# Interact in high and low parts one round sooner, and project in three fp32r passes

## What was changed

Tiles 0 to 2 get the form of interact that tile 3 had. ScalarE copies the main part of Z into fp32r (`high_main`), VectorE copies its last block (`high_x`) and subtracts to form the low part (`split_z`), all in the first round of the next tile; TensorE does three fp32r passes in place of one float32 matmul. Project of rounds 0 to 14 takes three fp32r passes too: ScalarE's copy of the mixed fields `u` is the high part, VectorE subtracts to form the low part (`split_u`), and a buffer of `p_u` is free only after that. Round 15 keeps the float32 project. In the rounds behind the loop, the result product of tiles 0 and 1 goes ahead of round 14's transposes, interact is spread anew and its low pass stands behind round 15's transposes, `out_stats` and `out_scale` of tile 2 move forward on VectorE, a gram and `turn_z` move forward on TensorE, and the last merge is done in two parts.

```diff
@@ -55,6 +55,7 @@
 
 
 ALL_GROUPS = (0, GROUPS // 2)
+EARLY, LATE = (0, GROUPS // 2 - CG), (GROUPS // 2 - CG, GROUPS // 2)
 MOVE_X = 2 * CG * ITEM
 FIRST = 4
 Z_PARTS = (range(0, 3), range(3, KX))
...
@@ -172,7 +177,7 @@
         p_y = ctx.enter_context(nc.psum_tensor("p_y", [P, 2, 512], F32))
         last_o, last_t, last_z = (p_tr, p_eg), p_u[0], p_gr
         last_h1 = [p_y[:, 0, :], p_y[:, 1, :]]
-        first_y, middle_y, last_y = p_u[0], p_o, p_tr
+        first_y, middle_y, last_y = p_eg, p_o, p_tr
         dense_banks = [p_u[0][:, :], p_u[1][:, :], p_y[:, 0, :], p_y[:, 1, :]]
 
         ids_in, ws_in, wsi_in, x_in, w1_in, bias_in, wl_in, mlp_in = (
...
@@ -341,14 +346,14 @@
             def fields(q):
                 k, c = divmod(q, CHUNKS)
                 pe.wait_ge(e_scaled, q + 1)
-                wait(pe, u_copied, q - 1)
+                wait(pe, u_split, q - 1)
                 for s in chunk_pairs(c):
                     lo, hi = touched(s)
                     at = 2 * (k * PAIRS + s)
                     for bk in range(lo // CB, hi // CB + 1):
                         b0, b1_ = max(lo, bk * CB), min(hi, bk * CB + CB - 1)
                         if bk > c:
-                            wait(pe, u_copied, q)
+                            wait(pe, u_split, q)
                         last = pe.matmul(
                             p_u[bk % 2][:, (b0 - bk * CB) * PROJ:(b1_ + 1 - bk * CB) * PROJ],
                             e[:, at:at + 2, :].rearrange("p h d -> p (h d)"),
...
@@ -369,10 +374,21 @@
                     pe.matmul(y_bank(q, h), bias_l[r, :], bias_r[r, :, :].rearrange("p b j -> p (b j)"),
                               start=True, stop=False, skip_group_check=True)
                 pe.wait_ge(u_copied, q + 1)
-                for h in range(2):
-                    r = slice(HALF * h, HALF * h + HALF)
-                    pe.matmul(y_bank(q, h), wgt[r, :], u[r, q % 2, :], start=False, stop=True,
-                              skip_group_check=True).then_inc(y_done, 1)
+                if q == ROUNDS - 1:
+                    for h in range(2):
+                        r = slice(HALF * h, HALF * h + HALF)
+                        pe.matmul(y_bank(q, h), wgt[r, :], u_last[r, :], start=False, stop=True,
+                                  skip_group_check=True).then_inc(y_done, 1)
+                    return
+                for weight, part in ((wgt_h, u_h), (wgt_l, u_h), (wgt_h, u_l)):
+                    if part is u_l:
+                        pe.wait_ge(u_split, q + 1)
+                    for h in range(2):
+                        r = slice(HALF * h, HALF * h + HALF)
+                        last = pe.matmul(y_bank(q, h), weight[r, :], part[r, q % 2, :], start=False,
+                                         stop=part is u_l, skip_group_check=True)
+                        if part is u_l:
+                            last.then_inc(y_done, 1)
 
             def sample_gram(q):
                 c = q % CHUNKS
...
@@ -392,32 +408,37 @@
             def interact(k, js, bank=p_o):
 
                 if js[0] == 0:
-                    pe.wait_ge(we_ready, KX)
                     wait(pe, h2_ready, k)
-                    pe.wait_ge(z_moved, k + 1)
-                    pe.wait_ge(sum_placed, k + 1)
+                    pe.wait_ge(we_split, KX)
+                    pe.wait_ge(z_early, k + 1)
                 for j in js:
                     if j == JX:
-                        pe.wait_ge(x_moved, k + 1)
-                    last = pe.matmul(bank[:, :], z_q[:, k % 2, j, :, :].rearrange("p b g -> p (b g)"), we[:, j, :], start=(j == 0),
-                                     stop=(j == KX - 1))
-                if js[-1] == KX - 1:
-                    last.then_inc(fin_done, 1)
+                        pe.wait_ge(z_high, k + 1)
+                    for weight in (we_h, we_l):
+                        pe.matmul(bank[:, :], z_h[:, j, :, :].rearrange("p b g -> p (b g)"), weight[:, j, :],
+                                  start=(j == 0 and weight is we_h), stop=False, skip_group_check=True)
+
+            def interact_low(k, bank=p_o):
+
+                pe.wait_ge(z_split, 2 * k + 2)
+                for j in range(KX):
+                    last = pe.matmul(bank[:, :], z_l[:, j, :, :].rearrange("p b g -> p (b g)"), we_h[:, j, :],
+                                     start=False, stop=(j == KX - 1), skip_group_check=True)
+                last.then_inc(fin_done, 1)
 
             def last_interact(k):
 
                 pe.wait_ge(y_normed, 2 * ROUNDS)
-                pe.wait_ge(we_split, KX)
-                pe.wait_ge(z_early, 1)
+                pe.wait_ge(z_early, k + 1)
                 for j in range(KX):
                     if j == JX:
-                        pe.wait_ge(z_high, 1)
+                        pe.wait_ge(z_high, k + 1)
                     for weight in (we_h, we_l):
                         for half, bank in enumerate(last_o):
                             pe.matmul(bank[:, 0:OUT_HALF], z_h[:, j, :, :].rearrange("p b g -> p (b g)"),
                                       weight[:, j, half * OUT_HALF:(half + 1) * OUT_HALF],
                                       start=(j == 0 and weight is we_h), stop=False, skip_group_check=True)
-                pe.wait_ge(z_split, 2 * 1)
+                pe.wait_ge(z_split, 2 * k + 2)
                 for half, bank in enumerate(last_o):
                     for j in range(KX):
                         last = pe.matmul(bank[:, 0:OUT_HALF], z_l[:, j, :, :].rearrange("p b g -> p (b g)"),
...
@@ -609,27 +631,28 @@
                         hidden2(k - 1)
 
             q, k = ROUNDS - 1, LAST
+            pe.wait_ge(h2_ready, k - 1)
+            pe.wait_ge(prod_done, q - 1)
+            result(first_y, slice(0, (k - 1) * P))
             transposes(q - 1)
             fields(q - 2)
+            pe.wait_ge(y_ready, 1)
             e_gram(q - 1)
-            interact(k - 1, range(0, 1))
+            interact(k - 1, range(0, 2))
             project(q - 2)
             sample_gram(q - 3)
-            interact(k - 1, range(1, 2))
+            interact(k - 1, range(2, 4))
             fields(q - 1)
-            interact(k - 1, range(2, 3))
+            interact(k - 1, range(4, KX))
             transposes(q)
-            interact(k - 1, range(3, 4))
+            interact_low(k - 1)
             e_gram(q)
             project(q - 1)
-            interact(k - 1, range(4, KX))
+            sample_gram(q - 2)
             fields(q)
-            sample_gram(q - 2)
+            pe.wait_ge(u_split, q)
+            turn_z(k - 1, p_u[0])
             project(q)
-            turn_z(k - 1, p_u[1])
-            pe.wait_ge(h2_ready, k - 1)
-            pe.wait_ge(u_copied, ROUNDS - 1)
-            result(first_y, slice(0, (k - 1) * P))
             sample_gram(q - 1)
             hidden1_by_parts(k - 1)
             sample_gram(q)
...
@@ -771,6 +797,12 @@
                 dve.tensor_tensor(e[:, at:at + n, :], e[:, at:at + n, :], bcast(rs[:, 0:n], DIM),
                                   ALU.mult).then_inc(e_scaled, 1)
 
+            def split_u(q):
+
+                dve.wait_ge(u_copied, q + 1)
+                dve.tensor_tensor(u_l[:, q % 2, :], p_u[q % 2][:, :], u_h[:, q % 2, :].bitcast(F32),
+                                  ALU.subtract).then_inc(u_split, 1)
+
             def norm_sum(q, h):
 
                 dve.wait_ge(sq_done, 2 * q + h + 1)
...
@@ -790,7 +822,7 @@
 
             def merge(k, span=ALL_GROUPS):
 
-                dve.wait_ge(gr_copied, CHUNKS * k + CHUNKS)
+                dve.wait_ge(gr_copied, CHUNKS * k + CHUNKS - (0 if span[1] == ALL_GROUPS[1] else 1))
                 dve.copy_predicated(
                     group_cols(k, slice(2, 2 + BLOCKS), span),
                     second[:, :].unsqueeze(2).unsqueeze(2).to_broadcast(
...
@@ -803,6 +835,24 @@
                 dve.tensor_tensor(we_l[:, j, :], we[:, j, :], we_h[:, j, :].bitcast(F32),
                                   ALU.subtract).then_inc(we_split, 1)
 
+            def high_x(k):
+
+                if k < LAST:
+                    dve.wait_ge(x_moved, k + 1)
+                dve.wait_ge(sum_placed, k + 1)
+                dve.wait_ge(zx_clear, 1)
+                wait(dve, fin_done, k)
+                dve.tensor_copy(z_h[:, JX, :, :], z_q[:, k % 2, JX, :, :]).then_inc(z_high, 1)
+
+            def split_z(k, main):
+
+                dve.wait_ge(z_early, k + 1)
+                dve.tensor_tensor(z_l[:, 0:JX, :, :], main, z_h[:, 0:JX, :, :].bitcast(F32),
+                                  ALU.subtract).then_inc(z_split, 1)
+                dve.wait_ge(z_high, k + 1)
+                dve.tensor_tensor(z_l[:, JX, :, :], z_q[:, k % 2, JX, :, :], z_h[:, JX, :, :].bitcast(F32),
+                                  ALU.subtract).then_inc(z_split, 1)
+
             def place_late(k):
 
                 dve.wait_ge(x_turned, 1)
...
@@ -871,6 +914,7 @@
             rows_scale(0)
```

(50 more changed lines are left out.)

## What the kernel has to compute

```python
e = jnp.stack([tbl_0[ids[:, 0]], ..., tbl_25[ids[:, 25]]], axis=1)
x = layer_norm(dense_t @ Wd.T, gd, bd)
y = layer_norm(jnp.einsum('bnd,ed->bne', sparse_t, Ws), gs, bs)
y = jnp.einsum('bne,pn->bep', y, Wsi)
y = layer_norm(y, gsi, bsi)
y = jnp.swapaxes(y, 1, 2)
T = jnp.concatenate([x[:, None, :], y], axis=1)
Z = jnp.einsum('bnd,bmd->bnm', T, T)
Zflat = Z[:, TRIL_I, TRIL_J]
out = layer_norm(Zflat @ Wl.T, gl, bl)
z = out * mask
h = jnp.concatenate([z, r_dense_t], axis=1)
h = jnp.maximum(h @ W_top1 + b_top1, 0.0)
h = jnp.maximum(h @ W_top2 + b_top2, 0.0)
y = h @ W_top3
```

## Baseline

| what | value |
|---|---|
| median of three runs | 172.99 us (172.33 to 173.1) |
| profiled execution, span of the core | 173.25 us, 171.2 us |
| busy: TensorE, VectorE, ScalarE, GpSimd | 144.6, 108.8, 79.7, 104.1 us |
| last gather's issue ends | 137.29 us |
| one fp32 step of interact (two passes) | 0.86 us |
| one project, both halves, without its bias | 0.86 us |
| fp32r passes of 256 columns in the last interact, five | 0.60 us |
| result product of two tiles, and its copy to the output row | 0.95 us, 0.60 us |
| copy of Z out of PSUM on ScalarE | 0.60 us |

### Profiler output for the unedited kernel

The page is one execution under the profiler, slowest core; times in us unless marked ns, Lnnn a source line. Parts: engine busy times, 40 slices in busy tenths (PEclk is TensorE's granted clock), DMA queues, the critical chain, the costliest instruction groups (busy, mean ns, idle before and its releaser), DMA issues.

```text
span 171.2 us, 4796 instructions
## 1 busy us (share of the span) xinstructions
PE 144.6 (84%) x1897; PEld 103.3 (60%) x1897; DVE 108.8 (64%) x420; ACT 79.7 (47%) x192; POOL 104.1 (61%) x114
## 2 busy tenths in 40 slices
PE   1791799599929649996999999989998999998985
PEld 1660466366428535655789674659785565587883
DVE  3798334688732684867676784767776867964400
ACT  3021335535474564543665564374547453832043
POOL 5797777777777777777777777777777700000000
PEclk9999579999996996999999999999999999999999
DMA  5601561281111111111111111111111100000000
GB/s 182 240 9 23 132 253 30 42 314 34 27 33 23 27 30 27 27 27 28 26 32 23 35 23 34 24 33 28 27 31 27 30 12 0 4 4 0 4 2 0
DMA packets 4952, 8.15 MB, mean 48 GB/s; under 512 B 2105, under 2 KB 2617, under 8 KB 4802
## 3 DMA queue, kind: packets, MB, share of 16 engines
q0 software_dynamic: 3328, 3.41, 10.2%
q1 hardware_dynamic: 1298, 3.99, 6.5%
q10 hardware_dynamic: 304, 0.45, 0.8%
HBM read 7.84 MB, written 0.00 MB: 46 GB/s over the span
## 4 chain that ended last, share of the span: by engine, by line
POOL 52%; PE 21%; issue 17%; DMA 3%; ACT 2%; DVE 2%; DVEq 0%; ACTq 0%
POOL e L285 52%; PE p_o L402 3%; PE p_gr L388 2%; PE p_u L352 2%; DMA e<-in_table,index 2%; PE p_y L461 2%; PE p_o L472 2%; DMA rows_in<-in_rows_in 2%; PE p_eg L337 1%; PE p_u L500 1%; PE p_y L374 1%; DVE z_s L794 1%; PE p_tr L417 1%; PE p_eg L417 1%; PE p_u L327 1%
## 5 line engine op out<-in xcount | busy, mean ns | idle before, releaser
L285 POOL DMA_INDIRECT e<-in_table,index x104 | 101.9, 979 | 32.6 <-issue 31.4
L777 DVE TENSOR_REDUCE ss<-sq 128x16 f32<-128x512 f32 x32 | 21.5, 681 | 14.4 <-ACT sq L947 14.4
L759 DVE SCALAR_TENSOR_TENSOR prod<-e,p_eg 128x64 f32<-128x64 f32 x104 | 16.0, 217 | 17.7 <-PE p_eg L337 17.5
L352 PE MATMUL p_u<-wt,e 128*128 128x192 f32 (+4 forms) x128 | 21.6, 314 | 0.5 <-DVE e L771 0.4
L352 PEld LDWEIGHTS p_u<-wt,e 128*128 128x128 f32 x128 | 19.9, 197 | 2.6 <-DVE e L771 1.5
L787 DVE TENSOR_TENSOR items<-p_y,rs 128x512 f32<-128x512 f32 x30 | 19.3, 686 | 1.3
L301 PE MATMUL p_tr<-setup,e 128*128 128x128 f32 x52 | 9.6, 303 | 12.0 <-DMA e<-in_table,index 12.0
L337 PE MATMUL p_eg<-gram_w,e_t 128*128 128x128 f32 x104 | 15.9, 295 | 2.8 <-ACT e_t L930 2.6
L947 ACT ACTIVATE sq<-p_y 128x512 f32<-128x512 f32 x30 | 16.1, 589 | 4.5 <-PE p_y L374 4.5
L301 PEld LDWEIGHTS p_tr<-setup,e 128*128 128x128 f32 x52 | 6.4, 150 | 18.4 <-DMA e<-in_table,index 11.3
L337 PEld LDWEIGHTS p_eg<-gram_w,e_t 128*128 128x128 f32 x104 | 14.1, 205 | 5.2 <-ACT e_t L930 4.0
(11 more groups left out here) (173 smaller groups left out, 218.0 us busy)
## 6 DMA issues: line engine op xcount, KB each, us to landing
e<-in_table,index POOLq DMA_INDIRECT x104, 2.4
wl<-in_wl SPq DMA_DIRECT2D x1, 1280.0 KB, 5.8
w<-in_w SPq DMA_DIRECT2D x1, 768.0 KB, 5.1
dense_wd<-in_dense_wd SPq DMA_DIRECT2D x1, 641.0 KB, 5.0
w_w<-in_w_w SPq DMA_DIRECT2D x1, 513.0 KB, 6.3
w_dense<-in_w_dense SPq DMA_DIRECT2D x1, 512.0 KB, 5.7
wsi_touch<-in_wsi_touch ACTq DMA_DIRECT2D x1, 247.0 KB, 5.2
setup<-in_setup ACTq DMA_DIRECT2D x1, 160.5 KB, 2.9
```

The costliest lines, as they stand in the source:

```text
L285: pool.indirect_dma_start(e[:, t, :], None, a["table"], bass.IndirectOffsetOnAxis(ap=index[:, t:t + 1], axis=0),).then_inc(first_rows if t ...
L352: last = pe.matmul(p_u[bk % 2][:, (b0 - bk * CB) * PROJ:(b1_ + 1 - bk * CB) * PROJ], e[:, at:at + 2, :].rearrange("p h d -> p (h d)"), wt[ ...
L759: last = dve.scalar_tensor_tensor(prod[:, t * DIM:(t + 1) * DIM], e[:, at + t, :], 1.0 / EMB, p_eg[:, t * DIM:(t + 1) * DIM], ALU.mult, AL ...
L777: dve.tensor_reduce(ss2[:, h, :], sq[:, h, :].rearrange("p (b j) -> p b j", j=PROJ), AX_X, ALU.add).then_inc(ss2_done, 1)
```

## Timing with the edit

The edit cost 2.4% of the run time.

The changed kernel takes 178.5 us (median of four runs, 176.43 to 179.36) against 172.99 us; the ratio of the two is 1.0245, interval 1.0167 to 1.0322. Run again, the changed kernel took 178.13 us (177.83 to 178.89) beside 172.22 us for the kernel before: ratio 1.0381, interval 1.0315 to 1.0448. The forecast was 174.0 us, 171.8 to 175.6.

What follows compares the result with a forecast made beforehand. GpSimd's row gathers were taken to set the pace until 137.3 us, leaving only rounds 12 to 15 to count. 173.0 + 2.3 lost - 1.3 given back = 174.0 us, range 171.8 to 175.6.

Steps and rivals of the forecast that it cites:

- the row gathers set the pace until 137.3 us: Whole kernel: GpSimd's row gathers set the pace until 137.3 us, so the change counts only in rounds 12 to 15.
- VectorE's price in round 14: Between round 12's scaling and round 14's row sums: splits of Z (about 1.1 us) and u (0.69 us), 1.8 us.
- round 14's fields and round 15's transposes start 1.5 us later: Rounds 14 and 15: part of VectorE's 1.8 us of splits is hidden, these starts move 1.5 us later.
- 2.3 us lost: Rounds 14 and 15: VectorE's splits and ScalarE's Z copy end round 15's projection about 2 to 2.5 us later.
- 1.3 us given back: At the end: statistics off round 15's path (0.6 us), gram's 0.3 us wait, shorter last merge; together about 1.3 us.
- the last merge is 0.30 us: Behind the last gram: of the full merge of 0.73 us, about 0.3 us stays.
- TensorE's passes: Interact: two passes, 0.86 us, become three of about 0.23 us; little gain, since most filled TensorE's wait for rows.
- Project, forecast to stay near 0.86 us: TensorE's project step: its time stays near 0.86 us, no gain.

Runs made afterwards that it cites:

- both moves: The changed kernel with all interact weight blocks split at the end of round 3 and project in float32 (no split of u): 172.05 us, ratio 1.0005.

## Looking back

### Why the prediction was wrong

**The cause.** The change makes the kernel 5.5 to 5.9 us slower by the medians (178.5 against 172.99 us, 178.13 against 172.22; ratio 1.0381, interval 1.0315 to 1.0448, in the second measurement) because VectorE delays TensorE in rounds 5 to 12, in two ways, and TensorE runs at half clock behind two of these delays. Tile 0's first interact pass waits 2.48 us for the last blocks of the weights' low parts, which stand behind the new split of Z in VectorE's list, and TensorE then runs at half clock; with the weights split one round sooner the kernel took 174.93 us, ratio 1.0063. Needing the split weights is by itself 1.53 us of that wait: so long TensorE waited when the kernel before was given this wait and nothing else. And the split of `u`, 0.685 us in each round, lies in VectorE's list beside the new work for Z; with project in float32 the kernel took 174.22 us, ratio 1.0108. With both undone it took 172.05 us, ratio 1.0005 (0.9968 to 1.0043) to the kernel before. Together they cost more than their sum, which fits that little of the waiting for rows was left to take them up.

Half clock came a second time where interact in parts and the split of `u` stand together. At round 11 VectorE scaled the items 0.66 us after the transposes began, where in the kernel before it did so 0.05 us ahead of them; TensorE then waited 1.85 us for tile 1's normalised output (1.14 before), the granted clock was 0.66 from 115 to 120 us, and the step to round 12 took 10.6 us against 8.9. With the weights split sooner that step still took 10.7 us; with either form undone, or both moves made, it took 8.8 to 9.3 us at full clock.

**What failed: the claim that the row gathers set the pace until 137.3 us, so that only rounds 12 to 15 count.** The forecast put nothing down for the rounds ahead of these, yet of the 4.9 us between the two profiled spans (176.1 against 171.2 us) 4.4 us stood already at round 12. The claim came from the chain of waits, more than half of which was gathers, and from two transposes that waited for rows. The timeline of the kernel before, TensorE and the last gather of round 7, shows otherwise:

```profile
57.96 0.55 PE L301 MATMUL p_tr<-setup,e 128*128 128x128 f32 x3 [1.41 <-DMA e<-in_table,index]
...
68.29 0.55 PE L301 MATMUL p_tr<-setup,e 128*128 128x128 f32 x3
...
71.07 0.94 POOL L285 DMA_INDIRECT e<-in_table,index  x1 [0.30 <-issue]
...
77.63 0.49 PE L301 MATMUL p_tr<-setup,e 128*128 128x128 f32 x3
...
124.51 0.55 PE L301 MATMUL p_tr<-setup,e 128*128 128x128 f32 x3 [0.34 <-DMA e<-in_table,index]
```

Between round 5 (57.96 us) and round 13 (124.51 us) no transposes waited for rows. Round 7's last gather was issued by 72.0 us and its transposes began at 77.63. In those rounds TensorE and VectorE set the pace and were catching up with the gathers, and they had caught up by only 0.34 us when round 13 came; rounds 14 and 15 waited another 0.35 and 0.29 us. The chain follows what released the end, and once round 13 waited for rows by a hair it ran back through gathers; it did not say how close the other path was. By an estimate from the sum of the three waits, about 1 us of delay in rounds 6 to 12 was free in this execution, and the change brought 4.4 us: round 12's transposes came at 121.96 us against 117.54. The room differs between executions: here a fall of the clock made the step from round 5 to 6 take 10.3 us, and in the run that only added the wait for the split weights, the same kernel up to there, it took 7.6.

**The wait for the weights was not seen.** The diff shows it: interact's first wait changes from the weights to their split, and the split of the last two blocks stood in round 4, and the change puts new VectorE work ahead of it. The price of 2.48 us was half of it. TensorE's granted clock fell to half around that wait (0.65 from 70 to 75 us, 0.67 from 75 to 80, 1.00 from 65 to 70), and the same interact, project and gram work up to round 7's transposes took 7.88 us, where with the weights split sooner it took 5.95. The Trainium skill, "TensorE: Matmul & The Clock Gate", section "Loop structure matters more than you think", says that whether matmuls stay at the full clock is determined by "your loop nest" and shows a long wait for DMA before every matmul as what drops it. The fall to 0.65 here agrees in kind, though this was a single wait, and for VectorE.

**VectorE's price in round 14: right in size, but it was not where the end was set.** I put 1.8 us of splits between round 12's scaling and round 14's row sums. From round 14's transposes to its row sums the kernel before took 2.80 us (131.34 to 134.14) and the changed one 4.57 (135.97 to 140.54), 1.77 more. Yet I let round 14's fields and round 15's transposes start 1.5 us later for it, and counted from round 14's transposes they started 0.6 us (7.01 us behind them against 6.45) and 0.2 us (8.58 against 8.41) later. In the kernel before, VectorE had scaled round 14's rows at 136.45 us and TensorE's list came to the fields only at 137.79, so 1.3 us of the delay found room; the wait for round 15's rows was 0.29 us.

**The last 30 us: right that costs and savings nearly cancel, wrong in the sum.** I forecast 2.3 us lost and 1.3 us given back in rounds 12 to 15, 1.0 us in all; from round 12's transposes to the end of the span the changed kernel took 0.5 us more (54.1 against 53.7). From round 15's transposes to the last interact the kernel before took 16.6 us (139.75 to 156.34) and the changed one 16.7 (144.55 to 161.27). Round 15's fields came 0.9 us later after its transposes (5.3 against 4.4 us), and the last merge is 0.30 us where it was 0.73, as forecast.

**TensorE's passes: right for interact, project gained as well.** A fp32r pass of 512 columns takes 0.23 us at full clock, as estimated, so three of them are 0.69 us against 0.86 for float32. Project, forecast to stay near 0.86 us, became three such passes too, 0.23 us apart at full clock. That gain of 0.17 us per step is small against what the subtractions on VectorE cost.

**What stays open.** How far the two delays add. Alone, the wait adds 2.2 us and the split of `u` 2.9 us by the medians of all runs, 1.8 and 1.0 us by the ratios; together they add 6.1 or 6.5. That a delay is free while TensorE still waits for rows later fits the traces: with interact in float32 and the split of `u` kept, TensorE waited 0.91 and 1.15 us for rows at rounds 10 and 13, and the kernel took 172.84 us (ratio 1.0035, interval 0.9996 to 1.0074); in the changed kernel no transposes waited after round 5. The share of each VectorE operation was not measured by itself. The split of `u` also frees the buffers of `p_u` later and holds up the third pass of project; between 57 and 125 us the changed kernel's trace shows one wait of TensorE for this split, 0.5 us of a weight load that moved one third pass by 0.2 us. So the split's time in VectorE's list is the likelier path, but no run parts the two.

### What to carry to other kernels

The engine that fills the chain of waits may lead by a hair: before calling a stretch free, look for the rounds in which the consumer really waited for that engine, and take those waits as all the slack that earlier rounds have in that execution. When an operand is split in parts, the time at which the split of the constant operand is ready becomes a wait of its first user; place it where VectorE has room, here one round sooner. Three fp32r passes save 0.17 us of TensorE per 512 columns here and cost 0.69 us of VectorE for the subtraction. Neither form alone gained time: with project back in float32 and the weights split sooner the ratio to the kernel before was 1.0005, with interact back in float32 it was 1.0035.

### What was not expected of the hardware

One idle gap on TensorE came with about twice its length of delay: 2.48 us of waiting and 4.7 us from round 6's transposes to round 7's (14.05 against 9.40 without the wait), of which 1.9 us are the same work at the lower clock. Not every gap does this. In the run with the weights split sooner TensorE waited 2.23 us at 80.37 us, and the granted clock from 80 to 85 us stayed at 1.00:

```profile
80.37 0.55 PE L452 MATMUL p_o<-setup,z 128*128 128x128 f32 x3 [2.23 <-DVE z L877]
```

```profile
80.00:85.00 5.00, 4.63 (x94) 3.96 (x95) 3.90 (x19) 2.90 (x9) 3.78 (x5) 1.00 0.14 30
```

The same kernel also differs from run to run by as much as such effects: the kernel before took 171.02 to 174.40 us in 31 runs on one chip, at mean granted clocks of 0.95 to 0.99.
